# Fourier layers of a vision tower: 64-row tiles for the last inverse step and the mode products, mode-innermost modes, later image transposes

### What does this kernel compute?

```python
for i in range(4):                      # tokenizer, h is (32, 32, 64, 64)
    x_ft = rfft2(h)
    lo = einsum('bixy,ioxy->boxy', x_ft[:, :, :12, :12], w_lo)
    hi = einsum('bixy,ioxy->boxy', x_ft[:, :, -12:, :12], w_hi)
    x1 = irfft2(lo and hi in place, zero elsewhere)
    x1 = relu(conv1x1(x1, w1[i], b1[i]))
    h = h + conv1x1(x1, w2[i], b2[i])
h = conv1x1(relu(conv1x1(h, q1)), q2)
h = h + attention(layernorm(h))
q, kv_scores, ind = ...                 # top 16 of 64*64 product keys, 8 heads
k, v = sums over 16 of kv_scores * keys_table[ind], values_table[ind]
h = h + causal_attention(q, k, v) @ Wo
```

### What does the change do?

The last inverse step uses only 64 of the 128 rows for each of its products, the halves that are not zero in the constant g. The mode products are split into two halves of 64 rows, each with 8 columns, and modes is laid out with the mode innermost, 8 values a mode in a partition in place of 16. The addition to modes is two instructions of 128 partitions instead of four of 64. The image transposes 5, 6 and 7 stand behind the mode products and the mid products behind w1. w1 is loaded among the early loads, and the first group does not wait for the later loads until its attention.

```diff
-        modes = sb("modes", J * 16)
+        modes = sb("modes", J * 2 * GB)
...
-        N_EARLY, N_LOADS = 13, 11
+        N_EARLY, N_LOADS = 14, 10
...
-            return (strided(mixed, t * 24, [(4, 6), (48, 12), (1, 4)]),
-                    strided(ps, (6 + t) * BANK, [(48, 6), (4, 12), (1, 4)]))
+            return (strided(mixed, 2 * t, [(4, 12), (48, 12), (1, 2)]),
+                    strided(ps, (6 + t) * BANK, [(24, 12), (2, 12), (1, 2)]))
...
-            loads = [(cst[:, :], const), (w2_all[:, :], w2s), (b2_all[0:2 * C, :], b2), (w2q_s[0:C + 1, 0:(2 * L + 1) * P], w2q),
+            loads = [(cst[:, :], const), (w1_all[:, :], w1s), (w2_all[:, :], w2s), (b2_all[0:2 * C, :], b2), (w2q_s[0:C + 1, 0:(2 * L + 1) * P], w2q),
...
                 pix_tile(4, 7, t1_full)
-                pix_tile(5, 4, t1_full)
-                pe.wait_ge(t1_act, n * 8 + 4)
-                pix_tile(6, 6, t1_full)
-                pe.wait_ge(t1_act, n * 8 + 5)
-                pix_tile(7, 7, t1_full)
 
                 pe.wait_ge(v_act, n * 2 + 2)
-                wait_apart(pe, t1_act, n * 8 + 6, pe_turns)
+                wait_apart(pe, t1_act, n * 8 + 3, pe_turns)
...
                 ins.then_inc(c_full, 1)
 
-                pe.wait_ge(t1_act, n * 8 + 8)
-                mid_layer(q_now, False).then_inc(q_full, 1)
-
                 pe.wait_ge(fw_sem, n * 16 + 16)
+                pe.wait_ge(t1_act, n * 8 + 5)
                 for kx in range(M1):
                     if kx % 6 == 0:
-                        pe.wait_ge(c_done, n * 2 + kx // 6 + 1)
+                        wait_apart(pe, c_done, n * 2 + kx // 6 + 1, pe_turns)
                     for ky in range(M1):
-                        j, q = kx * M1 + ky, ky % 4
-                        at = ((kx % 6) * 3 + ky // 4) * 16
-                        ins = mm(ps[32 * q:32 * q + 32, 6 + kx // 6, at:at + 16], fw_now[:, j * C:(j + 1) * C],
-                                 modes[:, j * 16:(j + 1) * 16], skip_group_check=True)
-                    if kx % 6 == 5:
-                        ins.then_inc(m_full, 1)
+                        j, q, at = kx * M1 + ky, ky % 4, (kx * 3 + ky // 4) * 2 * GB
+                        for half in range(2):
+                            r = (S * half, S * half + S)
+                            ins = mm(ps[32 * q:32 * q + 32, 6 + half, at:at + 2 * GB],
+                                     fw_now[r[0]:r[1], j * C:(j + 1) * C], strided(modes, j, [(J, 2 * GB)], r),
+                                     skip_group_check=True)
+                            if j == J - 1:
+                                ins.then_inc(m_full, 1)
+                for c in (5, 6, 7):
+                    pix_tile(c, c - 2, t1_full)
 
                 pe.wait_ge(m_act, n * 2 + 2)
                 for kyi in range(3):
+                    if kyi:
+                        pe.wait_ge(t1_act, n * 8 + 5 + kyi)
                     for b in range(GB):
                         ins = mm(ps[0:4 * M1, 2 + kyi, b * P:(b + 1) * P],
                                  mixed[:, (kyi * GB + b) * 48:(kyi * GB + b + 1) * 48], w1_now[:, :])
                     ins.then_inc(e_full, 1)
 
+                pe.wait_ge(t1_act, n * 8 + 8)
+                mid_layer(q_now, False)
                 pe.wait_ge(e_act, n + 1)
                 pe.wait_ge(e_dve, n * 2 + 2)
...
                     xqq, p = divmod(t, 2)
                     if t >= 6:
                         pe.wait_ge(rectified, n * 8 + 8 + t - 5)
-                    mm(ps[:, (6, 7, 2, 3, 4, 5, 6, 7)[t], :], cst[:, o + p * P:o + (p + 1) * P],
-                       zxT[:, xqq * BANK:(xqq + 1) * BANK]).then_inc(r_full, 1)
+                    r = slice(S * p, S * p + S)
+                    mm(ps[:, (6, 7, 2, 3, 4, 5, 6, 7)[t], :], cst[r, o + p * P:o + (p + 1) * P],
+                       zxT[r, xqq * BANK:(xqq + 1) * BANK]).then_inc(r_full, 1)
...
                 features_down(g, "xn1")
+                if isinstance(g, int) and g == 0:
+                    pe.wait_ge(loaded, 16 * N_LOADS)
...
             pe.wait_ge(built, 1)
-            pe.wait_ge(loaded, 16 * N_LOADS)
...
-                    copy(pix[:, c * BANK:(c + 1) * BANK], bank((6, 7, 5, 6, 7, 4, 6, 7)[c])).then_inc(t1_act, 1)
+                    copy(pix[:, c * BANK:(c + 1) * BANK], bank((6, 7, 5, 6, 7, 3, 4, 5)[c])).then_inc(t1_act, 1)
...
-                for c in range(3, 8):
+                for c in (3, 4):
...
                     copy(*mixed_tile(t)).then_inc(m_act, 1)
+                for c in (5, 6, 7):
+                    pix_tile(c)
...
-                copy(modes[:, :], strided(zero, 0, [(0, J * 16)])).then_inc(cleared, 1)
+                copy(modes[:, :], strided(zero, 0, [(0, J * 2 * GB)])).then_inc(cleared, 1)
...
             act.wait_ge(built, 1)
-            act.wait_ge(loaded, 16 * N_LOADS)
...
-                v.tensor_tensor(modes[0:2 * C, 0:16], modes[0:2 * C, 0:16], b2_all[0:2 * C, l * 16:(l + 1) * 16],
-                                ALU.add).then_inc(c_seq, 1)
+                dc = strided(modes, 0, [(2 * J, GB), (J, 2)], (0, 2 * C))
+                v.tensor_tensor(dc, dc, strided(b2_all, l * 16, [(4, GB), (1, 2)], (0, 2 * C)), ALU.add).then_inc(c_seq, 1)
...
-                    for h in range(2):
-                        r = (64 * h, 64 * h + 64)
-                        m = strided(modes, part * J // 2 * 16 + 2 * h, [(4, GB), (1, 2), (16, J // 2)], r)
-                        ins = v.tensor_tensor(m, m, strided(ps, 2 * BANK + part * J // 2, [(BANK, GB), (J, 2), (1, J // 2)], r),
-                                              ALU.add)
-                    ins.then_inc(c_done, 1)
+                    m = strided(modes, part * J // 2, [(2 * J, GB), (J, 2), (1, J // 2)])
+                    v.tensor_tensor(m, m, strided(ps, 2 * BANK + part * J // 2, [(BANK, GB), (J, 2), (1, J // 2)]),
+                                    ALU.add).then_inc(c_done, 1)
...
                 v.tensor_copy(*oT_tile(0, 1)).then_inc(att[0]["dve"], 1)
 
+                if isinstance(g, int) and g == 0:
+                    dve.wait_ge(loaded, 16 * N_LOADS)
...
             ins.then_inc(built, 1)
-            dve.wait_ge(loaded, 16 * N_LOADS)
...
```

More of the change, by code:

```diff
@@ L276, in build @@
         v_full, v_act = sem("vk_full"), sem("vk_act")
-        q_full = sem("mid_layer")
         c_full, c_done, c_seq = sem("modes_full"), sem("modes_done"), sem("modes_seq")
@@ L343, in _ @@
                      (wq_s[0:S + 1, :], wq), (wk_s[0:S + 1, :], wk), (wv_s[0:S + 1, :], wv), (wpk_s[0:S + 1, :], wpk),
-                     (wq2_s[0:S + 1, :], wq2), (wu_s[:, 0:4 * S], wu), (wo_s[:, 0:4 * S], wo), (bu_s[:, :], bu), (pk_s[:, :], pk),
-                     (w1_all[:, :], w1s)]
+                     (wq2_s[0:S + 1, :], wq2), (wu_s[:, 0:4 * S], wu), (wo_s[:, 0:4 * S], wo), (bu_s[:, :], bu), (pk_s[:, :], pk)]
             assert len(loads) == 1 + N_EARLY + N_LOADS
```

### What did one profiled run look like?

The page is one execution under the profiler, slowest core; times in us unless marked ns, Lnnn a source line. Parts: engine busy times, 40 slices in busy tenths (PEclk is TensorE's granted clock), DMA queues, the critical chain, the costliest instruction groups (busy, mean ns, idle before and its releaser), DMA issues.

```text
span 2875.6 us, 57664 instructions
## 1 busy us (share of the span) xinstructions
PE 1765.7 (61%) x22454; PEld 1359.4 (47%) x22454; DVE 1709.1 (59%) x4672; ACT 1211.2 (42%) x2729; POOL 1968.6 (68%) x2052
## 2 busy tenths in 40 slices
PE   7887867878736885568736885568736873002102
PEld 6656754656525654456535654456525652002001
DVE  1236855875666765666666865765666765573322
ACT  4433644555424553455424653445424551222110
POOL 0003777777777777777777777777777777777775
PEclk9998988989768987789668987789768986555556
DMA  2101231232222222232222222232222212222121
GB/s 104 66 34 55 85 119 51 87 118 87 52 87 86 85 85 55 87 118 87 53 86 86 85 85 55 86 118 86 53 86 86 85 51 55 52 52 52 51 51 36
DMA packets 75612, 215.51 MB, mean 75 GB/s; under 512 B 36425, under 2 KB 37834, under 8 KB 71344
## 3 DMA queue, kind: packets, MB, share of 16 engines
q0 software_dynamic: 65536, 134.35, 18.1%
q1 hardware_dynamic: 7728, 78.59, 7.3%
q10 hardware_dynamic: 2176, 0.52, 0.1%
HBM read 212.80 MB, written 0.52 MB: 74 GB/s over the span
## 4 chain that ended last, share of the span: by engine, by line
POOL 65%; issue 21%; PE 7%; DVE 4%; ACT 1%; DMA 1%; POOLq 0%; SPq 0%; DVEq 0%
POOL ring L1427 65%; PE ps L371 6%; PE ps L374 1%; DMA ring<-in_table,idx 1%; DVE modes L1004 1%; DVE kv L985 1%; ACT ring L829 0%; DVE ring L983 0%; DVE oneh L1219 0%; DVE oneh L1203 0%; DVE oneh L1221 0%; DVE sims L1224 0%; DVE sims L1206 0%; DVE oneh L1201 0%; SPq L349 0%
## 5 line engine op out<-in xcount | busy, mean ns | idle before, releaser
L1427 POOL DMA_INDIRECT ring<-in_table,idx x2048 | 1968.4, 961 | 882.5 <-issue 622.9
L985 DVE TENSOR_REDUCE kv<-ring 128x128 f32<-128x2048 f32 x128 | 464.4, 3636 | 281.0 <-ACT ring L829 277.6
L829 ACT ACTIVATE ring<-ring,wts 128x128 f32<-128x128 f32 x1264 | 376.3, 394 | 563.8 <-DMA ring<-in_table,idx 559.2
L371 PE MATMUL ps<-w_now,mixed 128*48 128x128 f32 x768 | 143.0, 370 | 211.5 <-ACT mixed L736 211.5
L371 PE MATMUL ps<-modes,fw_now 128*32 128x16 f32 x9216 | 125.6, 190 | 208.8 <-DVE modes L1004 187.0
L371 PEld LDWEIGHTS ps<-cst,pixT 128*128 128x128 f32 x2048 | 244.1, 200 | 12.4 <-issue 11.5
L1004 DVE TENSOR_TENSOR modes<-modes,ps 64x576 f32<-64x576 f32 x128 | 148.3, 1159 | 169.8 <-PE ps L371 167.7
L371 PE MATMUL ps<-cst,pixT 128*128 128x96 f32 x2048 | 244.8, 283 | 0.2
L371 PE MATMUL ps<-zxT,cst 128*128 128x512 f32 x512 | 228.3, 599 | 22.0 <-ACT zxT L736 22.0
L371 PEld LDWEIGHTS ps<-w_now,mixed 128*48 128x48 f32 x768 | 127.5, 174 | 220.2 <-ACT mixed L736 214.9
L371 PEld LDWEIGHTS ps<-modes,fw_now 128*32 128x32 f32 x9216 | 108.0, 115 | 252.1 <-DVE modes L1004 218.6
(11 more groups left out here) (184 smaller groups left out, 2848.6 us busy)
## 6 DMA issues: line engine op xcount, KB each, us to landing
fw_now<-in_fw SPq DMA_DIRECT2D x32, 2304.0 KB, 9.7
ring<-in_table,idx POOLq DMA_INDIRECT x2048
cst<-in_const SPq DMA_DIRECT2D x1, 568.5 KB, 3.8
img_in<-in_x SPq DMA_DIRECT2D x8, 64.0 KB
pk_s<-in_pk SPq DMA_DIRECT2D x1, 512.0 KB
out_h<-res ACTq DMA_DIRECT2D x8, 64.0 KB, 2.5
wq_s<-in_wq SPq DMA_DIRECT2D x2, 130.0 KB
w_all<-in_w1s SPq DMA_DIRECT2D x1, 256.0 KB
```

Source lines behind the costliest of these rows:

```text
L371: return nc.tensor.matmul(out_, lhsT, rhs, start=start, stop=stop, **kw)
L829: ins = nc.scalar.activation(rows, rows, ACT.Copy, scale=wts[:, k * K + m:k * K + m + 1])
L985: v.tensor_reduce(kv[:, k * P:(k + 1) * P], strided(ring, slot * K * P, [(1, P), (P, K)]), AX.X, ALU.add).then_inc(slots, 1)
L1427: pool.indirect_dma_start(out=ring[:, o:o + P], out_offset=None, in_=table, in_offset=bass.IndirectOffsetOnAxis(ap=idx[:, k * K + m:k * K ...
```

### How long did it take before?

| | us |
|---|---|
| median of 3 runs | 2880.48 |
| the profiled execution's own time | 2877.43 |
| its span | 2875.6 |
| GpSimd busy | 1968.6 (68%) |
| TensorE matmul busy | 1765.7 (61%) |
| VectorE busy | 1709.1 (59%) |
| ScalarE busy | 1211.2 (42%) |
| share of GpSimd's gathers in the chain that ended last | 65% |
| share of issue time in that chain | 21% |
| mean granted TensorE clock | 0.79 |

### What was expected?

GpSimd's gathers were taken to bound the kernel, with only group 0's layers before the first gather counting; 12.6 + 2.8 + 2.6 = 18 us off 2880.5 gave 2863 us, range 2854 to 2874.

### Faster or slower?

The edit cost 2.1% of the run time.

With the change the kernel takes 2940.27 us (median of 5 runs, 2938.64 to 2945.71) against 2880.48: a ratio of 1.0209, 95% interval 1.0195 to 1.0224. It is 60 us slower.

The account below looks back on a forecast made before the run.

Parts of the forecast that it names:

- GpSimd's gathers set the end: Whole kernel: GpSimd waits once, 258.6 us, for first table indices, then runs 2048 gathers at its own pace.
- only the first group counts: Fourier layers: savings count only in group 0, ahead of the first gather; in the seven others they become idle time.
- The rival in which ring slots hold GpSimd up: Later groups: delayed VectorE pieces make GpSimd wait 3 us or more in each of seven, about 2886 us; no separate chance.
- Mode products at "2.8 to 5.6 us, say 4": Mode products in each layer: 288 for 144, in one piece, 2.8 us before, 2.8 to 5.6 after, say 4.
- The net 0.7 us saved a layer: Each group 0 layer: earlier and dearer mode products and later copies net 0.7 us saved, 2.8 us in four.
- 3 us earlier products: Mode products: quicker additions to modes and transposes moved behind let them start some 3 us earlier.
- A saving of 3.4 us at each layer border: Last inverse step: paired 64-row products take about 3.6 us for 7.13, saving 3.4 us at three layer borders.
- The 2.4 us in the last layer: Last inverse step of the last layer: 2.4 us saved, as all eight copies have to be done there.
- The additions to modes at 0.7 us each: Additions to modes: four taking 4.75 us become two of full height, perhaps 0.7 us each.
- Later copies and mid products in front of the inverse step, 1.5 us: Before the inverse step: later copies of mixed and the mid products, now ahead of it, cost about 1.5 us.
- The earlier start, 2.6 us: First layer: no longer waits for all loads, 3.31 us in the chain, less 0.7 for w1's early load: 2.6 us saved.

### Why was the prediction wrong?

The main cause of the 60 us: splitting each mode product into two 64-row halves lengthened TensorE's loop over a Fourier layer from 1176 to 1753 instructions. In the first two of the eight groups TensorE then fetches the body again in every layer, with 2.0 to 2.8 us of waiting at a block of 256 instructions in the first group. The queue that carries instructions had 9 packets in the second layer where it had none. With the products whole again and all else of the change kept, the kernel took 2869.8 us. With the kernel before and its products merely issued twice (1752 instructions) it took 2936.5. With every second row of products issued twice (1464 instructions) it took 2887.0 and the second layer showed no such waits. Length alone doesn't decide it, though. The program holds this loop three times, for the first group, for the second, and once for all the others. In the others the body of 1753 instructions ran its second and third layers without a packet.

- That GpSimd's gathers set the end and only the time to the first indices counts: right. GpSimd's waits for indices grew from 258.6 to 320.5 us, its gaps between gathers stayed at 623 us, and the time grew by 59.8 us. That only the first group counts held for a saving but not for this loss: 8.2 us of the wait are for the second group's indices. The rival in which ring slots hold GpSimd up did not come: its wait for them is 0.3 us in all.
- Mode products at "2.8 to 5.6 us, say 4": this is the step that failed. The issue of the 576 records alone took 6.3 us in the second layer, 10.9 ns a record with its weight load, where the kernel before took 9.7: halving the rows and columns shortens nothing. Worse, they were taken as one piece with no cost but their own: the four gaps between their pieces took 9.5 us (2.30, 2.35, 2.50 and 2.35). What the instruction count does to the whole loop was not asked. Without the gaps the products would have come out at the top of that range: 288 such records in one piece took 2.78 us, so 576 would take about 5.6 (an estimate).
- The net 0.7 us saved a layer, from 3 us earlier products, 1.2 us dearer products and 1.5 us of later copies: by these terms it is 0.3 us, and 0.7 only if the additions count 3.4. The earlier products themselves came: they begin 9.3 us after the start of the layer's second step where it was 12.2.
- A saving of 3.4 us at each layer border from the 64-row last inverse step: right in itself, lost in the change. The step takes 3.70 us for 7.13. With whole products the next layer begins 3.63 us after it starts (6.97 before), as forecast. The 2.4 us in the last layer came too: the step after it begins 5.2 us after its start for 7.8. In the change the next layer begins only after 6.04 us, and its first step then takes 9.0 to 10.4 us for 7.3. Both are put down to the fetching as well, since neither is there with whole products.
- The additions to modes at 0.7 us each: right, 1.42 us for the two.
- Later copies and mid products in front of the inverse step, 1.5 us: close, 1.8 us with whole products (6.0 us from the end of the products to the inverse step, 4.2 before).
- The earlier start, 2.6 us: TensorE starts its first layer at 14.2 instead of 17.2 us, but keeps little of it. With whole products, where the later layers are 3.5 to 4.4 us shorter each, the first layer is 1.6 us longer than before: its gaps of issue in the products are 1.41 and 1.65 us for the one of 1.00 before, and its first step takes 10.8 us for 9.4. That the matmuls reach instructions sooner than they are fetched would explain it; this was not tested.
- Not in the sum: the granted clock. In the second layer after the change it averages 0.76 where it was 1.00. It fell within the first piece of the products (0.67 over its 1.40 us, 1.00 ahead of it), before any gap, and stayed at 0.50 through the gaps. With half of the split products left out it fell to 0.50 as well, without a gap; these products are enough by themselves. The transposes behind the products take 2.82 us for 1.53 and the w1 products 4.04 for 2.82.

The layer's 56.1 us against 36.1 with whole products thus add up: 12.8 us in the products with their gaps, 2.5 us of slower clock in the two steps behind them, 5.4 us at the border and in the first step, less 0.8 us of quicker additions.

The Trainium skill, "Runtime: NRT & Kernel Launch", section "Instruction fetch mechanics", says that an engine's instruction memory is refilled in blocks of 256 instructions, and that the one of TensorE holds 2048. The trace agrees with the block: pieces of 128 matmul records and packets of 16 KB. A loop shorter than 2048 instructions, which is eight such blocks, was not safe by that here: bodies of 1752 and 1753 were fetched anew in every pass of the first two groups, where they seem to touch eight blocks. The same skill, "TensorE: Matmul & The Clock Gate", "Part 3: Packing small matmuls — row/col tiling", says that matmuls in distinct row groups run concurrently; the last inverse step's 3.70 us for 7.13 agrees.

What stays open: that the place of the body decides is read from the three copies of the loop in two programs. No run moved a copy, and the third one also differs in that it stands inside an outer loop. The copy from the third group on is estimated to touch seven blocks and the other two eight, which points to a limit between the two. A pass of the longer body fetched 9 packets in the second layer though it touches eight blocks at most; what the ninth holds was not looked at. How much of the 3.6 us or so that each block costs, gap and piece together, is the fetch and how much its start was not separated.

### What carries over to other kernels?

Before a matmul inside a hardware loop is split, count the instructions of the loop body (four for each f32 matmul, two for each transpose here) and not only the array's time: here some 577 added instructions made the kernel 60 us slower, where the same change without them saved 10. Ask also where the body begins and ends: the same body was fetched anew at two places in the program and not at a third. In the trace the sign is regular: idle time put down to issue, in front of pieces of exactly 128 matmul records, and a growing count of packets on the instruction queue. A product of few columns is paid by the record, here 9.7 to 10.9 ns each in the first group, so that halving its columns and doubling its number makes it dearer.

### What did the runs show of the hardware?

- A TensorE loop body of 1176 and of 1464 instructions ran its second layer with no packet of the instruction queue and no fetch gap. At 1752 and 1753 the second layer had 10 and 9 packets, and every layer of groups 0 and 1 had gaps.
- The same bodies of 1752 and 1753 instructions, in the third copy of the loop, which runs groups 2 to 7, had no packet in the second and third layers of each of these groups, and their 576 product records ran without a gap of issue. By the cuts in the products that copy touches seven blocks of 256 and the other two eight (an estimate).
- In the first group a block of 256 product instructions, while fetched, took 1.3 to 2.0 us to issue and was followed by 1.4 to 2.7 us of waiting: 3.4 to 4.0 us from one block to the next.
- In the first group a piece of 128 records of 64x8 products took 1.38 us; 288 records of 128x16 took 2.95 us: 10.8 and 10.2 ns a record, though the latter move twice the columns. The rate is not fixed: in the second layer of group 4 the 576 records of 64x8 took 9.21 us in one piece, 16.0 ns each, and why was not looked at.
- 288 records of 64x8 products without a gap left the granted clock at 0.50 behind them, where 288 of 128x16 in the same layer of another kernel left it at 1.00.
